# State-space layer: every fifth product with B on GpSimd, the convolution on TensorE, e+1 on ScalarE, the split pieces spaced apart

### What does this kernel compute?

```python
u = up_x @ W_up + b_up
left, right = jnp.split(u, 2, axis=-1)
xp = jnp.pad(left, ((0, 0), (K - 1, 0), (0, 0)))            # K = 3
conv = sum((conv_w[:, k] * xp[:, k:k + Lq, :] for k in range(K))) + conv_b
x = jax.nn.silu(conv)
delta = jax.nn.softplus(x @ W_delta + b_delta)
...   # B = x @ W_B + b_B, C = x @ W_C + b_C, A = -exp(A_log)
...   # h[t] = exp(delta[t] * A) * h[t-1] + delta[t] * x[t] * B[t]
...   # y[t] = sum over the states of C[t] * h[t], plus D_skip * x[t]
...   # out = (y * silu(right)) @ W_down + b_down
```

### What does the change do?

- 12 of the 64 products with B of a pass go to GpSimd. ScalarE copies the spread delta*x of such a step out of PSUM first, one step ahead, and GpSimd multiplies it four steps ahead of the scan that takes it.
- TensorE spreads delta*x one step ahead of delta, and its bank is free again once the product or the copy has read it.
- The convolution is three matrix products with diagonal matrices, summed in PSUM; ScalarE takes it out with bias and the factor 0.5, so one VectorE instruction less is needed for the SiLU. e+1 is an ACTIVATE.
- The subtractions of the split move from steps 41, 42, 45, 46 to 43, 44, 49, 50, and the copies that follow them from 43, 44, 47, 48 to 47, 48, 53, 54.

```diff
+    by_pool = lambda i: i % NP % 5 == 4
 ...
+        if n == 19:
+            pe.wait_ge(s["right_in"], p + 1)
+            pe.wait_ge(s["cleared"], 1)
+            for tap in range(3):
+                ins = pe.matmul(two(k.bank[7]), w(f"conv{tap}"), left[:, :, tap:L + tap],
+                                start=(tap == 0), stop=(tap == 2))
+            ins.then_inc(s["conv"], 1)
 ...
+        if n == 20:
+            act.wait_ge(s["conv"], p + 1)
+            act.wait_ge(s["halved"], 1)
+            act.activation(conv[:], k.bank[7][:], ACT.Identity, bias=half_b[:], scale=0.5).then_inc(s["conv_in"], 1)
 ...
             act.activation(e[:], e[:], ACT.Exp, scale=-1.0).then_inc(s["e"], 1)
+            act.wait_ge(s["e"], p + 1)
+            act.activation(u[:], e[:], ACT.Identity, bias=1.0).then_inc(s["u"], 1)
 ...
-        if n in (43, 44, 47, 48):
+        if n in (47, 48, 53, 54):                                  # scalar: copies of the split
 ...
-        if n in (41, 42, 45, 46):
+        if n in (43, 44, 49, 50):                                  # gpsimd: subtractions of the split
 ...
-        if n == 17:
-            dve.wait_ge(s["left_in"], p + 1)
-            link(dve.tensor_scalar(two(conv[:]), left[:, :, 0:L], taps[:, 0:1], w("conv_b"), ALU.mult, ALU.add))
-        if n == 18:
-            link(dve.scalar_tensor_tensor(two(conv[:]), left[:, :, 1:L + 1], taps[:, 1:2], two(conv[:]),
-                                          ALU.mult, ALU.add))
-        if n == 19:
-            dve.scalar_tensor_tensor(two(conv[:]), left[:, :, 2:L + 2], taps[:, 2:3], two(conv[:]),
-                                     ALU.mult, ALU.add).then_inc(s["conv"], 1)
         if n == 23:
             dve.wait_ge(s["tanh_c"], p + 1)
-            link(dve.scalar_tensor_tensor(conv[:], tc[:], 1.0, conv[:], ALU.add, ALU.mult))
-        if n == 24:
-            dve.tensor_scalar(xs[:, p % 2, :], conv[:], 0.5, None, ALU.mult).then_inc(s["x"], 1)
+            dve.scalar_tensor_tensor(xs[:, p % 2, :], tc[:], 1.0, conv[:], ALU.add, ALU.mult).then_inc(s["x"], 1)
 ...
-        if n == 31:
-            dve.wait_ge(s["e"], p + 1)
-            dve.tensor_scalar(u[:], e[:], 1.0, None, ALU.add).then_inc(s["u"], 1)
 ...
             pe.wait_ge(s["resets"], 1)
+            spread_dx(0)
             for i in range(ALL + HOLD):
+                if i + 1 < ALL:
+                    spread_dx(i + 1)       # waits for the product or the copy of step i-2
                 if i < ALL:
-                    spread_rows(i)
+                    spread_delta(i)        # waits for the scan of step i-3, as before
 ...
             for i in range(ALL):                                   # scalar
-                act.wait_ge(s["bc"], 2 * i + 1)
+                if i + 1 < ALL and by_pool(i + 1):
+                    m = pooled[i + 1]
+                    act.wait_ge(s["bx"], i + 2)
+                    if m >= 2:
+                        act.wait_ge(s["pdbx"], m - 1)
+                    act.activation(dxs[:, m % 2, :], k.bank[DELTA_X[(i + 1) % AHEAD]][:], ACT.Copy).then_inc(s["dx_in"], 1)
+                act.wait_ge(s["bc"], i + 1)
 ...
+                j = i + AHEAD + 1                                  # gpsimd, behind the product with C of step i
+                if j < ALL and by_pool(j):
+                    m = pooled[j]
+                    pool.wait_ge(s["dx_in"], m + 1)
+                    pool.wait_ge(s["b_in"], j // NP + 1)
+                    if m >= 2:
+                        pool.wait_ge(s["h"], steps[m - 2] + 1)
+                    pool.tensor_tensor(pdbx[:, m % 2, :], dxs[:, m % 2, :], bm[:, j // NP % 2, :], ALU.mult) \
+                        .then_inc(s["pdbx"], 1)
 ...
-                if i < ALL:
-                    dve.wait_ge(s["bc"], 2 * i + 2)
+                if i < ALL and not by_pool(i):                     # vector
+                    dve.wait_ge(s["bx"], i + 1)
```

More of the change, by code:

```diff
@@ L57, in tables @@
         layout([("left", P), ("right", P), ("delta", P), ("wb", P), ("wc", P), ("down", P), ("b_left", 1),
-                ("b_right", 1), ("conv_w", 3), ("conv_b", 1), ("b_delta", 1), ("b_b", 1), ("b_c", 1),
+                ("b_right", 1), ("conv0", P), ("conv1", P), ("conv2", P), ("conv_b", 1), ("b_delta", 1), ("b_b", 1), ("b_c", 1),
                 ("skip", 1), ("b_down", 1), ("a_log", 64)]),
@@ L1793, in state_space @@
     ALL = PASSES * NP
-    s = k.semaphores("ssm", ["left", "left_in", "right", "right_in", "tanh_r", "conv", "tanh_c", "x", "delta", "z", "e", "u",
+    by_pool = lambda i: i % NP % 5 == 4
+    pooled = [0]
+    for i in range(ALL):
+        pooled.append(pooled[-1] + by_pool(i))
+    steps = [i for i in range(ALL) if by_pool(i)]
+    s = k.semaphores("ssm", ["bx", "dx_in", "pdbx", "halved", "cleared", "conv_in", "left", "left_in", "right", "right_in", "tanh_r", "conv", "tanh_c", "x", "delta", "z", "e", "u",
                              "ln", "b", "b_in", "c", "c_in", "gate", "ready", "rest", "split", "packed0", "packed1", "packed2", "packed3",
@@ L1799, in state_space @@
     home, sb = k.room(number)
+    half_b = sb("ssm_half_b", [P, 1])
     two = lambda ap: ap.rearrange("p (b t) -> p b t", b=NB)
@@ L1816, in sync @@
         if p >= 2:
-            sp.wait_ge(s["bc"], 2 * NP * (p - 1))
+            sp.wait_ge(s["bc"], NP * (p - 1))
+            sp.wait_ge(s["bx"], NP * (p - 1))
         for g in range(4):
@@ L1841, in tensor @@
             pe.matmul(k.bank[7][:], w("right"), k.xn[:, p % 2, :], start=True, stop=True).then_inc(s["right"], 1)
+        if n == 19:
[5 more added lines that the diff above has]
+            ins.then_inc(s["conv"], 1)
         if n == 27:
             pe.wait_ge(s["x"], p + 1)
-            pe.wait_ge(s["right_in"], p + 1)
+            pe.wait_ge(s["conv_in"], p + 1)
             pe.matmul(k.bank[7][:], w("delta"), xs[:, p % 2, :], start=True, stop=True).then_inc(s["delta"], 1)
@@ L1872, in scalar @@
             act.activation(gate[:, p % 2, :], right[:], ACT.Tanh, scale=0.5).then_inc(s["tanh_r"], 1)
-            act.wait_ge(s["conv"], p + 1)
-            act.activation(tc[:], conv[:], ACT.Tanh, scale=0.5).then_inc(s["tanh_c"], 1)
+            act.wait_ge(s["conv_in"], p + 1)
+            act.activation(tc[:], conv[:], ACT.Tanh).then_inc(s["tanh_c"], 1)
             k.table(act, "natural_log_exp_and_others")
@@ L1899, in scalar @@
             act.activation(parts[:, v, 0, :], (delta, dx)[v][:], ACT.Copy).then_inc(s["split"], 1)
-        if n in (43, 44, 47, 48):
-            part, v = (n - 39) // 4, (n - 39) % 4
+        if n in (47, 48, 53, 54):
+            part, v = (n - 41) // 6, (n - 41) % 6
             act.wait_ge(s["rest"], 4 * p + 2 * (part - 1) + v + 1)
@@ L1908, in gpsimd @@
             prepare_gpsimd(k, pool, s, p)
-        if n in (41, 42, 45, 46):
-            part, v = (n - 41) // 4, (n - 41) % 2
+        if n in (43, 44, 49, 50):
+            part, v = (n - 43) // 6, (n - 43) % 6
             whole = (delta, dx)[v][:] if part == 0 else rest[:, v, :]
@@ L1913, in gpsimd @@
             pool.tensor_tensor(rest[:, v, :], whole, parts[:, v, part, :], ALU.subtract).then_inc(s["rest"], 1)
-    taps = w("conv_w")
     def vector(dve, p, n):
@@ L1921, in vector @@
             dve.wait_ge(k.w_loaded[G], 16)
-            link(dve.memset(left[:, :, 0:2], 0.0))
-        if n == 17:
-            dve.wait_ge(s["left_in"], p + 1)
-            link(dve.tensor_scalar(two(conv[:]), left[:, :, 0:L], taps[:, 0:1], w("conv_b"), ALU.mult, ALU.add))
-        if n == 18:
-            link(dve.scalar_tensor_tensor(two(conv[:]), left[:, :, 1:L + 1], taps[:, 1:2], two(conv[:]),
-                                          ALU.mult, ALU.add))
-        if n == 19:
-            dve.scalar_tensor_tensor(two(conv[:]), left[:, :, 2:L + 2], taps[:, 2:3], two(conv[:]),
-                                     ALU.mult, ALU.add).then_inc(s["conv"], 1)
+            dve.memset(left[:, :, 0:2], 0.0).then_inc(s["cleared"], 1)
+            dve.tensor_scalar(half_b[:], w("conv_b"), 0.5, None, ALU.mult).then_inc(s["halved"], 1)
         if n == 23:
             dve.wait_ge(s["tanh_c"], p + 1)
-            link(dve.scalar_tensor_tensor(conv[:], tc[:], 1.0, conv[:], ALU.add, ALU.mult))
-        if n == 24:
-            dve.tensor_scalar(xs[:, p % 2, :], conv[:], 0.5, None, ALU.mult).then_inc(s["x"], 1)
+            dve.scalar_tensor_tensor(xs[:, p % 2, :], tc[:], 1.0, conv[:], ALU.add, ALU.mult).then_inc(s["x"], 1)
         if n == 25:
@@ L1958, in run, with programs @@
         dbx = sb("ssm_dbx", [P, AHEAD, T])
+        dxs, pdbx = sb("ssm_dxs", [P, 2, T]), sb("ssm_pdbx", [P, 2, T])
         h, hc = sb("ssm_h", [P, HOLD, T]), sb("ssm_hc", [P, HOLD, T])
         with nc.Block(no_gpsimd_drain=True) as block:
-            programs(nxt, block, y, gated, dbx, h, hc)
-    def programs(nxt, block, y, gated, dbx, h, hc):
+            programs(nxt, block, y, gated, dbx, dxs, pdbx, h, hc)
```

(28 more changed lines are left out.)

### Where does the old version spend its time?

How to read it: one execution, slowest core, us unless ns; L and a number is a source line. 1 busy time by engine, 2 the same in 40 slices (tenths; PEclk the granted TensorE clock), 3 DMA queues, 4 the chain that set the end, 5 groups by cost and what they waited for, 6 DMA issues and landing times. The chain is left out here.

```text
span 2002.0 us, 23695 instructions
## 1 busy us (share of the span) xinstructions
PE 1791.4 (89%) x7574; PEld 933.2 (47%) x7581; DVE 1526.3 (76%) x2509; ACT 869.6 (43%) x2051; POOL 704.0 (35%) x802
## 2 busy tenths in 40 slices
PE   6879998999999799989998999888888788789998
PEld 2335654555555466546665555432222322225555
DVE  5868876555555488647776888699999999998887
ACT  2225544555545455435553333544354443333332
POOL 3632322334333222322220000167677676660000
PEclk9989999999999899969998999989999999899999
DMA  6000000000000000010000000000000000000000
GB/s 242 1 0 0 1 0 1 1 1 1 1 1 1 1 0 1 0 43 1 2 1 1 1 0 0 11 5 3 14 0 17 0 11 6 0 0 1 0 1 21
DMA packets 9771, 19.94 MB, mean 10 GB/s; under 512 B 1072, under 2 KB 8368, under 8 KB 8752
## 3 DMA queue, kind: packets, MB, share of 16 engines
q1 hardware_dynamic: 9648, 18.42, 2.7%
HBM read 14.22 MB, written 1.05 MB: 8 GB/s over the span
## 5 line engine op out<-in xcount | busy, mean ns | idle before, releaser
L2050 POOL TENSOR_TENSOR ssm_hc<-ssm_h,ssm_cm 128x512 f32<-128x512 f32 x256 | 334.7, 1309 | 154.5 <-DVE ssm_h L2094 154.5
L2094 DVE TENSOR_TENSOR_SCAN ssm_h<-banks,ssm_dbx 128x512 f32<-128x512 f32 x256 | 310.0, 1211 | 2.3 <-DVE ssm_dbx L2086 2.3
L337 PE MATMUL banks<-ffn_x_high,up_high 128*128 128x512 f32 x544 | 283.2, 521 | 13.9 <-ACT ffn_s1g L876 9.6
L1996 PE MATMUL banks<-ssm_hc,const 128*128 128x512 f32 x512 | 272.3, 613 | 12.2 <-DVE ssm_gated L2071 9.3
L2034 ACT ACTIVATE banks<-banks,a_neg 128x510 f32<-128x510 f32 x256 | 167.1, 659 | 246.6 <-PE banks L1983 245.7
L338 PE MATMUL banks<-ffn_x_low,up_high 128*128 128x512 f32 x544 | 216.7, 398 | 0.0
L339 PE MATMUL banks<-ffn_x_high,up_low 128*128 128x512 f32 x544 | 216.2, 397 | 0.0
L1518 POOL TENSOR_SCALAR wide_pin<-wide_pin,wide_rden 128x256 f32<-128x256 f32 x256 | 117.6, 479 | 226.2 <-DVE wide_rden L1536 226.2
L2086 DVE TENSOR_TENSOR ssm_dbx<-banks,ssm_bm 128x512 f32<-128x512 f32 x256 | 171.3, 669 | 13.1 <-PE banks L1986 11.2
L373 POOL TENSOR_TENSOR x_norm<-x_centred,x_square 128x512 f32<-128x512 f32 x32 | 41.3, 1291 | 397.4 <-ACT x_square L368 397.4
L1714 ACT ACTIVATE ffn_th<-banks 128x512 f32<-128x512 f32 (+1 forms) x136 | 81.3, 598 | 212.5 <-PE banks L339 190.4
(11 more groups left out here) (227 smaller groups left out, 3390.1 us busy)
## 6 DMA issues: line engine op xcount, KB each, us to landing
ssm_packed<-ssm_parts SPq DMA_DIRECT2D x48, 64.0 KB, 2.0
up_whole<-in_up SPq DMA_DIRECT2D x1, 2304.0 KB, 14.7
weights<-in_weights SPq DMA_DIRECT2D x1, 2048.0 KB, 22.6
up_whole<-in_up SPq DMA_DIRECT2D x1, 2048.0 KB, 8.2
half<-in_half SPq DMA_DIRECT2D x1, 1440.0 KB, 17.5
weights<-in_weights SPq DMA_DIRECT2D x1, 1168.0 KB, 24.9
weights<-in_weights SPq DMA_DIRECT2D x1, 1152.0 KB, 7.7
const<-in_const SPq DMA_DIRECT2D x1, 1042.0 KB, 9.7
```

Source lines behind the costliest of these rows:

```text
L337: pe.matmul(out, w_high, x_high, start=True, stop=False)
L1996: pe.matmul(k.bank[5][:], k.c("hot")[:, P - row:2 * P - row], hc[:, i % HOLD, :], start=(i % NP == 0), stop=(i % NP == NP - 1)).then_inc(s ...
L2050: pool.tensor_tensor(hc[:, i % HOLD, :], h[:, i % HOLD, :], cm[:, i // NP % 2, :], ALU.mult) \
L2094: dve.tensor_tensor_scan(h[:, n % HOLD, :], k.bank[DELTA[n % AHEAD]][:], dbx[:, n % AHEAD, :], 0.0, ALU.mult, ALU.add).then_inc(s["h"], 1)
```

### How fast was the old version?

| what | number |
|---|---|
| time, median of 3 runs | 2005.69 us (2003.79 to 2007.4) |
| time of the profiled execution | 2003.8 us |
| its span in the profile | 2002.0 us |
| busy share of the span: PE, DVE, ACT, POOL | 89%, 76%, 43%, 35% |
| scans of the layer (L2094, x256), first and last start | 1306.4 us, 1798.2 us |
| scan, mean, and all of them | 1211 ns, 310.0 us |
| product with B on DVE (L2086, x256), mean, and all | 669 ns, 171.3 us |
| product with C on POOL (L2050, x256), mean, and all | 1309 ns, 334.7 us |
| DVE, one pass: convolution L1925, L1927, L1930, mean | 523, 725, 726 ns |
| DVE, one pass: L1936 (half of the SiLU) and L1943 (e+1), mean | 399, 399 ns |
| POOL, one pass: four subtractions of the split (L1913), mean | 1155 to 1158 ns |

### What was predicted before the run?

VectorE was taken to bound the state-space layer. Moved products (28 us) and other work leaving VectorE (8) gave 36 us; less 3, 6 and 1 that left 26, so 1979 us, taken as 1978, range 1969 to 1991.

### Faster or slower?

Run time stayed within half a per cent, down by 0.21%.

The changed kernel takes 2001.18 us (median of 15 runs, 1997.09 to 2005.4) beside 2004.09 us before (15 runs, 2002.87 to 2008.15): 0.9979 of the time, 95% interval 0.9971 to 0.9987. That is some 3 us by the medians and 4 by the ratio, where 26 were forecast, and it lies outside the range. The profiled execution spans 1998.4 us.

What follows compares the result with a forecast made beforehand.

Steps and rivals of the forecast that it cites:

- VectorE bounds the layer, 1.71 us from product to product, a moved product saves 0.58 us.: State-space layer: VectorE busy 118.7 of a pass's 123 us; 48 products taken from it give 28 us if nothing becomes late.
- VectorE still bounds, by a small margin.: Five steps after the move: GpSimd needs 7.6 us, VectorE 8.0 us, so VectorE still sets the pace.
- The four state buffers absorb 3 of 5 us around steps 40 to 50, 6 us lost in three passes with TensorE's waits included, and 1 us for the later normalized input.: Steps 40 to 50: GpSimd has 22.4 us against VectorE's 17; 2 us lost a pass, 6 in all, plus 1 for input.
- The convolution, half of the SiLU and e+1 leave VectorE, 8 us: In three passes these instructions leave VectorE, some 2.7 us each pass, 8 us together.
- 3 us given back: Sixth layer, where TensorE bounds: the first pass's convolution costs about 3 us, a float32 product taking some 1 us.
- The strongest way to a slower kernel: GpSimd's product grows to 1.63 us.: State-space layer: five steps take 9.8 us instead of 8.55, 60 us over the layer, about 2065 us in all.

### Why was the prediction wrong?

Predicted were 1978 us, measured 2001.18. The forecast took 36 us off VectorE, gave back 10, and got 26. Of this 29 us were to come in the state-space layer itself; it became only 6.3 us shorter (485.5 us from first to last scan, after 491.8), and the whole kernel 3 us.

**The main cause: GpSimd's time was priced at 7 us, and it cost over 20.** Twelve products a pass bring GpSimd to 102.1 us of 122 and to 7.6 us of every 8.0 in undisturbed steps. That leaves it no slack for the pieces of the next pass (the normalized input, four subtractions) or for a moved product that waits for its copy in front of the products with C. TensorE's waits for GpSimd's product with C grew from 2.3 us in 7 waits to 25.1 us in 30, and since TensorE took its work in order, the spreads behind them came late to VectorE: it waited 10.7 us for them, and 3.8 without any moved product. With the same 48 products cut to a quarter of their width, which shortens GpSimd's time (0.454 in place of 1.267 us each) and leaves the copies and the waits in the program as they are, the layer took 464.7 us: 20.8 us of the missing gain came back, 11.8 of them idle time of VectorE and 8.2 shorter VectorE instructions.

Point by point:

- **"VectorE bounds the layer, 1.71 us from product to product, a moved product saves 0.58 us."** Right where nothing else is woven in: five steps there take 7.96 us after the change, four of 1.71 and one of 1.13. Right as a saving, wrong as a gain: without any moved product, all else as changed, the layer took 482.2 us, so the 48 products, which were to give 28 us, made it 3.3 us longer.
- **"VectorE still bounds, by a small margin."** This step failed. A margin of 0.4 us in 8.0, an average over steady steps, was taken as enough; with the three products for steps 14, 19 and 24 of a pass's 64 back on VectorE the layer took 477.0 us, 8.5 us less than with all twelve, though VectorE had 7 us more to do.
- **"The four state buffers absorb 3 of 5 us around steps 40 to 50, 6 us lost in three passes with TensorE's waits included, and 1 us for the later normalized input."** The term that was mis-sized: 7 us, where GpSimd's full-width products cost 20.8. At the place named VectorE idled nothing at steps 40 to 49 and 0.7 us a pass at steps 50 to 54; against the kernel with quarter-wide products, steps 50 to 59 took 4.8 us more in all. Most of the loss, 13.7 us, sits at steps 15 to 39, where nothing had been charged, and there it is waits and stretched instructions together. Only one crowded place of the pass was counted. TensorE's wait for the normalized input itself hardly grew, from 3.3 to 4.0 us.
- **"The convolution, half of the SiLU and e+1 leave VectorE, 8 us", with 3 us given back.** The instructions left. But the forecast charged TensorE only in the sixth layer. In this one the six matmuls hold the in-order queue for 2.74 us, the decays on ScalarE fall behind two table loads, and a scan waits 2.21 us. With only the convolution put back on VectorE the layer took 481.2 us against 485.5; put back beside the quarter-wide products, 461.1 against 464.7, with 8.9 us more VectorE instructions. With products moved, it took more than it gave in this layer; without, as much (steps 15 to 24 take 21.1 us a pass both in the kernel before and with no product moved). Still the layer without moved products gained 9.6 us where the forecast had 8. Most of what paid for the convolution's stalls came from waits that the forecast had left at nothing: VectorE's waits for the spread delta*x fell from 11.2 to 3.8 us. Whether the earlier spread or the new places of the split's pieces did this was not tried.
- **"The strongest way to a slower kernel: GpSimd's product grows to 1.63 us."** The collision was the right one, the victim the wrong one. The moved products stayed at 1.27 us. It was VectorE's instructions with all inputs in SBUF that grew, four of them a pass from 0.67 us to between 0.96 and 1.35, and the product of the layer's output with the gate from 1.22 to 1.47; all of VectorE's instructions in the layer together took 8.2 us more than in the kernel with quarter-wide products.

In sum, the layer gained 6.3 us where 29 were forecast. The change without the moved products gained 9.6 us, where 8 were forecast. The 48 products were to bring 28 less 7, that is 21 us, and took 3.3 away: a miss of some 24 us, which is more than the whole. Of it 20.8 us hang on how long GpSimd holds its queue. Measured against the full 28 us, 10 us more are missing even with the quarter-wide products, and what they hang on stays open.

The Trainium skill, page "SBUF — State Buffer", section "Who interferes with whom", says that a VectorE instruction with two SBUF inputs contends with a GpSimd instruction that reads SBUF, and that the order of issue decides which of the two waits. The traces agree on both: before, VectorE started first and kept 0.67 us while GpSimd took 1.63 (all but the product with the gate, which already started behind GpSimd); after, GpSimd was already running and VectorE took 1.17 and 1.35 us, while products that read one input from PSUM stayed between 0.65 and 0.69 us throughout.

### What carries over to other kernels?

Before moving work to an engine "with room", add its load at the crowded places of the schedule, not over the average, and ask what waits for it in order: here, with GpSimd at 95% in steady steps, a late piece was hardly made up, and the in-order queues behind it took over the delay. An idle gap of a helper engine can be what keeps two engines that share a path apart; fill it, and the collision moves to the engine that bounds. A burst on an engine that is busy 85% of the time is not free either: compare it with the lead that the engine has, not with its idle share, and test each part of a combined change alone, since here the products without the convolution on TensorE (1994.27 us) and the convolution without the products (1997.27) both did better than the two together (2001.18).

### What did the runs show of the hardware?

- Instructions of VectorE with all inputs in SBUF wait behind a running GpSimd instruction: scalar_tensor_tensor of 128x512 went from 0.67 or 0.73 us to between 0.96 and 1.72 us. It ended 0.55 us after that GpSimd instruction did: in the changed kernel GpSimd still had 0.63, 0.80, 0.42, 0.57 and 0.92 us to go, and VectorE's instructions took 1.17, 1.35, 0.97, 1.12 and 1.47 us.
- The tensor_scalar of the SiLU, one SBUF input, went from 0.40 to 1.45 us, 0.28 us longer than GpSimd still had to go (1.17 us). The first tensor_scalar of the convolution took 0.52 us in all three traces that have it, but where it started behind GpSimd, that had only 0.14 us left, so this does not show that it can't be held up.
- Scans (one input in PSUM) kept 1.21 us.
- A float32 matmul over 128x512 stands as two in the trace. The three of the convolution, six in the trace, held TensorE for 2.74 us, one alone for 1.02 us.
- A GpSimd product of 128x128 took 0.454 us, one of 128x512 1.267 us: width to a quarter, time to 36%.
